# Fetching x by indexed row gathers and adding the last rows to an early stored residual, in a gated cross-attention and expert network

## Chip, cores and metric

One NeuronCore of a Trainium2 chip runs the whole program. The metric is the device time of one execution in microseconds (us). The program is one launch; the host only lays the inputs out.

## The reference, cut to what matters

The residual `x` has 8 batches of 128 rows with 256 columns (1 MB of float32). Four gated blocks are added to it, one after the other, each computed from the layer norm of the `x` of that moment:

```
x = x + jnp.tanh(g_xattn[0]) * _L0_xattn_ref(ctx_2048, ctx_2048, _layernorm(x), L0_xattn_ssm_kernel, L0_xattn_D, 8)   # long convolution
x = x + jnp.tanh(g_ffn[0]) * _L0_ffn_ref(_layernorm(x), ...)                     # 8 experts, top 2, and shared ones
x = x + jnp.tanh(g_xattn[1]) * _L1_xattn_ref(_layernorm(x), ctx_2048, ctx_2048)  # causal attention, 16 heads
x = x + jnp.tanh(g_ffn[1]) * _L1_ffn_ref(_layernorm(x), ...)                     # 32 experts, top 6, and shared ones
return x
```

## The kernel before, in words

The residual lives in the SBUF tile `X`, with one row of each batch in each partition: `X[:, b, :]` are the 128 rows of batch `b`. The instruction streams of the engines are written out by hand, and semaphores alone set the order. T = 1024 rows are worked on in two halves of 512 (`HALF`, batches 0 to 3 and 4 to 7, `HB` = 4).

Start. ScalarE's queue issues the load of `X` as two DMAs of four batches each (L357), which raise `in_x[0]` and `in_x[1]` by 16. SyncE's queue loads the convolution's lags (L215, stored to DRAM and read back as the Toeplitz tiles, L226) and the reversed context `kT` (L219). GpSimd makes the identity `ident` by a memset (L306) and a select (L308), which count in `pool_const`, and then the products of keys and values of the convolution: head 0 in two parts (L323, first part `kv_begun`), head 1, then head h as soon as TensorE has finished head h-2 (`conv_done`). VectorE takes the batch statistics of `X` (L556, one instruction for each batch), aggregates them (L536), runs a chain of small Newton steps for the reciprocal square root (L538 to L549, each waits for the one before), and writes the normed rows `xh` (L561, eight instructions). TensorE waits for `pool_const` of 2 and for `in_x[0]`, then runs three warming matmuls on `X` that nobody reads (`keep_clock`, L901), then convolves head 0 (`convolve`, L915 to L919), transposes the normed rows (L894), and convolves heads 1 to 15. VectorE weighs each result with the transposed queries (`weigh`, L573) and reduces it (`reduce`, L577). When its products are through, GpSimd makes two more constants, splits the first weights of the experts (`first_low`, L339), and clears `KBD`, the tile for the block-diagonal keys (L349).

Middle. The experts of layer 0 and layer 1 run in `experts`: a weight tile is loaded by SyncE (`expert_loads`, L248), split in a high and a low part, and multiplied in three passes (L954 and L974). Between the two layers stands the attention; its last step for batch `b` is VectorE's `add_heads`, which adds the heads to `X[:, b, :]` (L827) and counts in `o_out`, four for each batch, so that 32 means that the last batch has been added. After that, nothing writes `X` until the end. The weight tiles 0 and 1 of layer 1 are issued ahead of `expert_loads(1)` (the lines before L297), and tile 2 is the first that `expert_loads(1)` issues; ScalarE's first use of tile 2 is the cast at L393.

End. TensorE transposes the sum of the experts to rows (`to_rows`, L1049), four pairs of batches, each into a PSUM bank. For each pair, VectorE adds bank times gate to `X` (`add_pair`, L601, `x_new`), and SyncE issues a store of that pair to `out` (L299) and at last waits for all four.

Of the kernel before, what the change touches and what calls it, by code (L numbers as in the profile page):

```python
# [22 lines left out]
U32 = mybir.dt.uint32  # L23
# [3 lines left out]
P = 128  # L27
B, S, D = 8, 128, 256
# [3 lines left out]
NHALF = T // HALF  # L32
HB = HALF // S
# [25 lines left out]
def build(nc, a, out):  # L59
    with ExitStack() as ctx:  # L60
        def sb(name, shape, dt=F32):
            return ctx.enter_context(nc.sbuf_tensor(name, shape, dt))

        def sem(name):
            return ctx.enter_context(nc.semaphore(name))


        X = sb("X", [P, B, D])
        xh = sb("xh", [P, B, D])
# [5 lines left out]
        tgates = sb("tgates", [P, 4])  # L75
        bnst = sb("bnst", [P, B, 6])
        mv = sb("mv", [P, B, 2])
        rstd = sb("rstd", [P, B])
        nt1 = sb("nt1", [P, B])
        nt2 = sb("nt2", [P, B])  # L80
        magic = sb("magic", [P, B], U32)
# [65 lines left out]
        bank = [psum[:, k, :] for k in range(8)]  # L147


        in_x = [sem(f"in_x{h}") for h in range(NHALF)]  # L150
# [2 lines left out]
            ("in_V", "in_gates", "in_small", "in_kbd"))  # L153
        in_lags, lags_ready, lags_out = sem("in_lags"), sem("lags_ready"), sem("lags_out")
        in_toep = [sem(f"in_toep{k}") for k in range(TOEP)]
        pool_const, pool_kbd0 = sem("pool_const"), sem("pool_kbd0")
        dve_step = sem("dve_step")
        act_gates = sem("act_gates")
        norm_ready = sem("norm_ready")
# [7 lines left out]
        x_new = sem("x_new")  # L167
# [9 lines left out]
                             "pt_ready", "pt_out", "pv_ready", "o_out"))  # L177
        c_stats = sem("c_stats")
        comb_rest = sem("comb_rest")
        out_done = sem("out_done")  # L180

        comb_dram = [nc.dram_tensor("comb_rows0", (EXPERTS[0], T), F32, kind="Internal").ap(),
                     nc.dram_tensor("comb_rows1", (ROUTED[1] * P // CHUNK, T), F32, kind="Internal").ap()]
# [29 lines left out]
        @block.sync  # L213
        def _(sp):
            sp.dma_start(lag_rows[:, P:], a["lags"]).then_inc(in_lags, 16)  # L215
            sp.wait_ge(lags_ready, 2)
            sp.dma_start(lag_dram, lag_rows[:, 0:P + D]).then_inc(lags_out, 16)
            for t in range(KT):
                sp.dma_start(kT[:, t], a["ctx_T_rev"][:, t]).then_inc(in_kT[t], 16)  # L219
            sp.wait_ge(lags_out, 16)  # L220


            toeplitz = bass.AP(lag_dram.tensor, lag_dram.offset + 1, [[1, P], [P + D, A_HEADS], [1, D]])

            def load_toep(h, k):
                sp.dma_start(toep[k], toeplitz[:, bass.ds(h, 1), :].rearrange("p o l -> p (o l)")).then_inc(in_toep[k], 16)  # L226

            for k in range(TOEP):
                load_toep(k, k)
            with sp.Fori(1, A_HEADS // TOEP) as i:  # L230
                for k in range(TOEP):
                    sp.wait_ge(conv_done, TOEP * i + (k + 1 - TOEP))
                    load_toep(TOEP * i + k, k)
            sp.wait_ge(pool_kbd0, 1)
            for h in range(TH):
                rows = slice(h * C_HD, (h + 1) * C_HD)
                for t in range(KT):
                    sp.dma_start(KBD[rows, :, t, h, :], a["ctx_T"][t, rows]).then_inc(in_kbd, 16)

            def expert_loads(n):  # L240
                q, R = L[n], ROUTED[n]

                def weights(t, k):
                    if isinstance(t, int) and t < 4:
                        sp.wait_ge(q["first_lo"], (2, 4, 7, 6)[t])
                    if not isinstance(t, int) or t >= 3:
                        sp.wait_ge(q["wlo_d"], t - 2)
                    sp.dma_start(w_raw[:, k, :], a[f"w{n}"][t + 2]).then_inc(w_in[n][k], 16)  # L248

                def combine(r, k):  # L250
                    if n == 0:
                        src = comb_dram[0][r].unsqueeze(0).broadcast_to([P, T])
                        sp.dma_start(cb[k], src).then_inc(c_in[n][k], 16)
                    else:
                        c = P // CHUNK
                        src = comb_dram[1][bass.ds(r * c, c), :].unsqueeze(1).broadcast_to([c, CHUNK, T])
                        sp.dma_start(cb[k], src).then_inc(c_in[n][k], 16)

                for t in range(3):
                    weights(t, t % 2)  # L260
                sp.wait_ge(q["comb_copied"], 2)
                if n == 0:
                    sp.dma_start(comb_dram[0], combT[0:EXPERTS[0], :]).then_inc(q["comb_out"], 16)
                else:
                    rep = HID[1] // CHUNK

                    def store(e0, e1, done):
                        sp.dma_start(comb_dram[1][e0 * rep:e1 * rep].rearrange("(e c) t -> e c t", c=rep),
                                     combT[e0:e1, :].unsqueeze(1).broadcast_to([e1 - e0, rep, T])).then_inc(done, 16)

                    store(0, 2, q["comb_out"])
                sp.wait_ge(q["comb_out"], 16)
                for k in range(2):
                    combine(k, k)
                for t in range(3, SHARED[n]):
                    weights(t, t % 2)

                def routed(i, k):
                    weights(2 * i + (SHARED[n] + k), (SHARED[n] + k) % 2)
                    if n == 1 and isinstance(i, int) and k == 0:  # L280
                        store(2, EXPERTS[1], comb_rest)
                        sp.wait_ge(comb_rest, 16)
                    sp.wait_ge(q["sc_done"], 4 * i + 2 * (k + 1))
                    combine(2 * i + (k + 2), k)

                for k in range(2):
                    routed(0, k)
                with sp.Fori(1, routed_pairs[n] - 1) as i:
                    for k in range(2):
                        routed(i, k)  # L290

            expert_loads(0)
            sp.wait_ge(L[0]["wlo_d"], NT[0] - 3)
            for k in range(2):
                sp.dma_start(w_raw[:, k, :], a["w1"][k]).then_inc(w_in[1][k], 16)
            expert_loads(1)
            for q in range(B // 2):  # L297
                sp.wait_ge(x_new, 8 + q + 1)
                sp.dma_start(out[2 * q:2 * q + 2].rearrange("b s d -> s b d"), X[:, 2 * q:2 * q + 2, :]).then_inc(out_done, 16)  # L299
            sp.wait_ge(out_done, 16 * (B // 2))  # L300


        @block.gpsimd
        def _(pool):
            def diagonal(m, n):
                pool.memset(m[:], 0.0).then_inc(pool_const, 1)  # L306
                pool.wait_ge(pool_const, n)
                pool.affine_select(out=m[:], in_=m[:], compare_op=ALU.not_equal, fill=1.0,  # L308
                                   base=0, pattern=[[-1, P]], channel_multiplier=1).then_inc(pool_const, 1)

            diagonal(ident, 1)


# [21 lines left out]
            def first_low(n, parts):  # L335
                for t, down in parts:
                    k, cols = t % 2, slice(GU, WCOLS) if down else slice(0, GU)
                    pool.wait_ge(L[n]["whi_d" if down else "whi_gu"], t + 1)
                    pool.tensor_tensor(w_lo[k][:, cols], w_raw[:, k, cols], w_hi[k][:, cols].bitcast(F32),  # L339
                                       ALU.subtract).then_inc(L[n]["first_lo"], 1)  # L340
# [8 lines left out]
            pool.memset(KBD[:], 0.0).then_inc(pool_kbd0, 1)  # L349
            first_low(0, FIRST_LOW[4:])  # L350
            first_low(1, FIRST_LOW)


        @block.scalar
        def _(act):
            for h in range(NHALF):
                act.dma_start(X[:, h * HB:(h + 1) * HB, :],  # L357
                              a["x"][h * HB:(h + 1) * HB].rearrange("b s d -> s b d")).then_inc(in_x[h], 16)
            act.dma_start(gates[:], a["gates"].unsqueeze(0).broadcast_to([P, 4])).then_inc(in_gates, 16)
            act.wait_ge(in_toep[1], 16)  # L360
            for k in range(2):
# [144 lines left out]
        def _(dve):  # L506
# [74 lines left out]
            dve.tensor_tensor(lag_rows[:, P:P + 1], lag_rows[:, P:P + 1], lag_rows[:, P + D:], ALU.add).then_inc(lags_ready, 1)  # L581
            for b in range(B):
                if b % HB == 0:
                    dve.wait_ge(in_x[b // HB], 16)
                batch_statistics(b)
            statistics(0, B)
            norm_rows(0, B)
# [10 lines left out]
            def add_pair(q, ready, gate, before):  # L598
                dve.wait_ge(ready, q + 1)
                rows = X[:, 2 * q:2 * q + 2, :].rearrange("p b d -> p (b d)")  # L600
                dve.scalar_tensor_tensor(out=rows, in0=bank[q], scalar=tgates[:, gate:gate + 1], in1=rows,  # L601
                                         op0=ALU.mult, op1=ALU.add).then_inc(x_new, 1)
                if before < 8:
                    dve.wait_ge(x_new, before + q + 1)
                    for b in (2 * q, 2 * q + 1):
                        batch_statistics(b)
# [274 lines left out]
            norm_rows(HB, B)  # L881
            experts(1, 2)
            for q in range(B // 2):
                add_pair(q, L[1]["yT_ready"], 3, 8)


        @block.tensor
        def _(pe):
# [30 lines left out]
                pe.matmul(bank[5 + 2 * k], near, kv1, start=False, stop=True).then_inc(conv_done, 1)  # L919

            pe.wait_ge(pool_const, 2)
            pe.wait_ge(in_x[0], 16)
            keep_clock(3, 0, X[:, 0:2, :].rearrange("p b d -> p (b d)"))
            convolve(0, 0, 16, first=True)
            for h in range(NHALF):
# [275 lines left out]
```

## Time and profile before

| | us |
|---|---|
| two runs, median | 704.42 |
| lower and higher run | 703.95, 704.9 |
| span of the profiled execution, first to last instruction | 701.0 |
| TensorE matmul busy | 659.5 (94%) |
| VectorE busy | 452.2 (65%) |
| ScalarE busy | 255.7 (36%) |
| GpSimd busy | 61.5 (9%) |

The profiled execution's own time is given as its span, 701.0 us; the two timed runs are 3.0 to 3.9 us longer, which is what lies outside of the first and the last instruction. The names PE, DVE, ACT, POOL and SP in the rows are TensorE, VectorE, ScalarE, GpSimd and SyncE; PEld is TensorE's weight load; a "q" behind a name is the engine's instruction queue, where the issue of a DMA is shown. L12 is line 12 of the kernel before.

### The profile page before, as it was taken

How to read it: one execution, taken by the hardware profiler on the slowest of the kernel's cores; microseconds unless marked ns; L12 is line 12 of the kernel's file. 1: busy time of each engine (PE TensorE's matmuls, PEld its weight loads, DVE VectorE, ACT ScalarE, POOL GpSimd, SP SyncE). 2: the span in 40 equal slices, each digit the busy share in tenths (PEclk: the TensorE clock that was granted, in tenths of full speed). 3: DMA queues.
4: the chain of work that ended last, by engine and by line, in shares of the span. 5: the costliest groups of instructions: out<-in, count | busy, mean ns of one | idle time of the engine just before them, and what ended most of it. 6: DMA issues, size and time to landing. Idle time of an engine off the chain costs nothing.

```text
span 701.0 us, 9279 instructions
## 1 busy us (share of the span) xinstructions
PE 659.5 (94%) x2926; PEld 504.2 (72%) x2926; DVE 452.2 (65%) x859; ACT 255.7 (36%) x469; POOL 61.5 (9%) x42
## 2 busy tenths in 40 slices
PE   5999599999979999984999999999999999999997
PEld 2544487888737778763788888888888888888885
DVE  7799854656597787682565665566665556556664
ACT  1200253433335556531333333433433333333332
POOL 3579220000000002010000000000000000000000
PEclk9999899999999999997999999999999999999999
DMA  7210302332100001005455444444444444444431
GB/s 223 86 45 1 80 29 103 107 112 97 46 0 1 0 1 46 2 22 134 138 122 118 112 110 108 109 105 105 107 115 109 111 113 113 109 111 107 105 83 60
DMA packets 23859, 59.68 MB, mean 85 GB/s; under 512 B 2713, under 2 KB 8889, under 8 KB 23713
## 3 DMA queue, kind: packets, MB, share of 16 engines
q1 hardware_dynamic: 21777, 56.44, 32.0%
q10 hardware_dynamic: 2064, 3.01, 1.3%
q8 instruction: 10, 0.16, 0.1%
q14 instruction: 8, 0.07, 0.0%
HBM read 56.90 MB, written 2.55 MB: 85 GB/s over the span
## 4 chain that ended last, share of the span: by engine, by line
PE 80%; DVE 12%; issue 3%; DMA 3%; ACT 2%; DVEq 1%; ACTq 0%
PE psum L954 46%; PE psum L974 21%; PE psum L1102 4%; PE psum L1092 3%; DVE arena L577 3%; PE psum L1115 2%; DVE nt L538 1%; DMA arena<-comb_rows 1%; PE psum L894 1%; PE psum L1091 1%; DMA comb_rows<-arena 1%; DVE bnst L556 1%; DVE arena L815 1%; DVE arena L811 1%; DMA X<-in_x_dram 1%
## 5 line engine op out<-in xcount | busy, mean ns | idle before, releaser
L954 PE MATMUL psum<-xT_hi,w_hi 128*128 128x512 f32 x472 | 188.2, 399 | 13.8 <-DVE arena L716 8.9
L954 PE MATMUL psum<-xT_hi,w_lo 128*128 128x512 f32 x472 | 188.5, 399 | 0.0
L954 PE MATMUL psum<-xT_lo,w_hi 128*128 128x512 f32 x472 | 187.3, 397 | 0.0
L714 DVE TENSOR_TENSOR arena<-arena 128x512 f32<-128x512 f32 x104 | 72.0, 692 | 168.1 <-ACT arena L397 156.5
L397 ACT ACTIVATE arena<-psum 128x512 f32<-128x512 f32 x118 | 70.4, 598 | 229.2 <-PE psum L954 229.2
L954 PEld LDWEIGHTS psum<-xT_hi,w_hi 128*128 128x128 f32 x472 | 89.3, 189 | 36.8 <-issue 12.3
L954 PEld LDWEIGHTS psum<-xT_lo,w_hi 128*128 128x128 f32 x472 | 89.0, 189 | 21.8 <-issue 0.2
L954 PEld LDWEIGHTS psum<-xT_hi,w_lo 128*128 128x128 f32 x472 | 89.1, 189 | 21.2
L402 ACT CAST h_hi<-arena 128x512 fp32r<-128x512 f32 x118 | 72.9, 617 | 75.7 <-DVE arena L716 63.1
L974 PE MATMUL psum<-h_hi,w_hi 128*128 128x512 f32 x236 | 93.1, 394 | 0.0
L974 PE MATMUL psum<-h_lo,w_hi 128*128 128x512 f32 x236 | 93.0, 394 | 0.0
L974 PE MATMUL psum<-h_hi,w_lo 128*128 128x512 f32 x236 | 91.8, 389 | 0.0
L721 DVE TENSOR_TENSOR h_lo<-arena,h_hi 128x512 fp32r<-128x512 f32 x118 | 81.6, 692 | 10.8 <-ACT h_hi L402 6.2
L716 DVE TENSOR_TENSOR arena<-arena,psum 128x512 f32<-128x512 f32 x104 | 71.4, 687 | 3.5
L974 PEld LDWEIGHTS psum<-h_hi,w_hi 128*128 128x128 f32 x236 | 44.3, 188 | 11.0
L974 PEld LDWEIGHTS psum<-h_hi,w_lo 128*128 128x128 f32 x236 | 44.3, 188 | 10.2
L974 PEld LDWEIGHTS psum<-h_lo,w_hi 128*128 128x128 f32 x236 | 44.3, 188 | 9.7
L729 DVE TENSOR_TENSOR w_lo<-w_raw,w_hi 128x512 fp32r<-128x512 f32 x51 | 35.0, 686 | 15.8 <-ACT w_hi L393 15.8
L393 ACT CAST w_hi<-w_raw 128x512 fp32r<-128x512 f32 x55 | 33.9, 616 | 10.4 <-DMA w_raw<-in_w_dram 10.4
L339 POOL TENSOR_TENSOR w_lo<-w_raw,w_hi 128x512 fp32r<-128x512 f32 (+1 forms) x14 | 15.1, 1100 | 218.6 <-ACT w_hi L378 160.2
L1102 PEld LDWEIGHTS psum<-V,arena 128*128 128x128 f32 x256 | 31.2, 192 | 2.9 <-issue 1.6
L1102 PE MATMUL psum<-V,arena 128*128 128x17 f32 (+1 forms) x256 | 31.4, 255 | 1.3 <-ACT arena L481 1.1
(119 smaller groups left out, 598.7 us busy)
## 6 DMA issues: line engine op xcount, KB each, us to landing
arena<-comb_rows SPq DMA_DIRECT2D x52, 512.0 KB, 3.7
w_raw<-in_w_dram SPq DMA_DIRECT2D x57, 384.0 KB, 4.9
arena<-lag_rows_dram SPq DMA_DIRECT2D x16, 128.0 KB, 2.9
comb_rows<-arena SPq DMA_DIRECT2D x1, 1320.0 KB, 14.1
V<-in_ctx_v_dram ACTq DMA_DIRECT2D x1, 1088.0 KB, 7.1
X<-in_x_dram ACTq DMA_DIRECT2D x2, 512.0 KB, 4.1
arena<-in_ctx_T_rev_dram SPq DMA_DIRECT2D x2, 512.0 KB, 6.5
KBD<-in_ctx_T_dram SPq DMA_DIRECT2D x16, 64.0 KB, 2.7
```

The lines of the kernel that those rows point to most:

```text
L393: act.copy(w_hi[k][:, :GU], w_raw[:, k, :GU]).then_inc(q["whi_gu"], 1)
L397: act.activation(sg[:, h * HALF:(h + 1) * HALF], bank[2 * h], ACT.Silu).then_inc(q["silu_done"], 1)
L402: act.copy(h_hi[k][:, cols], hh[:, cols]).then_inc(q["hhi_done"], 1)
L577: dve.tensor_reduce(oA[:, :, bass.ds(h * A_HD, A_HD)], prod[k], AX.X, ALU.add).then_inc(conv_out, 1)
L714: dve.tensor_tensor(hh[:, cols], sg[:, cols], cb[slot][:, cols], ALU.mult).then_inc(q["sc_done"], 1)
L716: dve.tensor_tensor(hh[:, cols], hh[:, cols], bank[2 * h + 1], ALU.mult).then_inc(q["h_done"], 1)
L721: dve.tensor_tensor(h_lo[k][:, cols], hh[:, cols], h_hi[k][:, cols].bitcast(F32), ALU.subtract).then_inc(q["hlo_done"], 1)
L729: dve.tensor_tensor(w_lo[k][:, :GU], w_raw[:, k, :GU], w_hi[k][:, :GU].bitcast(F32), ALU.subtract).then_inc(q["wlo_gu"], 1)
L954: mm = pe.matmul(bank[2 * h + g], wp[:, w], xp[:, c, x], start=m == 0, stop=m == 3 * KT - 1)
L974: mm = pe.matmul(bank[4 + 2 * c + h], wp[:, w], hp[:, x], start=first and m == 0, stop=last and m == 2, skip_group_check=True)
L1092: pe.matmul(bank[j], qc[k][:, t, :], KBD[:, bass.ds(b, 1), t, h:h + HQ, :].rearrange("p o h s -> p (o h s)"), start=False, stop=True).then ...
L1102: mm = pe.matmul(out_bank(b)[:, c:c + C_HD + 1], PTs[j % 2][:, h, :], V[:, bass.ds(b, 1), head, :].rearrange("p o c -> p (o c)"), start=Tr ...
```

## The change

The load of `X` leaves ScalarE's queue. GpSimd first fills a tile `row_of` with the row numbers b*128 + partition, and then issues eight indirect DMAs, one for each batch, that gather the 128 rows named there. This stands ahead of the making of `ident`. The counts that are waited for go from 16 to 16 times 4.

The whole of `X` is stored to `out` by SyncE once `o_out` has reached 32, ahead of `expert_loads(1)`. At the end VectorE no longer adds to `X`: it writes bank times gate to `xh`, and GpSimd issues an accumulating indirect DMA for each batch, which adds these rows to those in `out`.

```
+        row_of = sb("row_of", [P, B], U32)
...
+        x_rows = a["x"].rearrange("b s d -> (b s) d")
+        out_rows = out.rearrange("b s d -> (b s) d")
... SyncE
+            sp.wait_ge(o_out, 4 * B)
+            sp.dma_start(out.rearrange("b s d -> s b d"), X[:]).then_inc(rest_out, 16)
             expert_loads(1)
-            for q in range(B // 2):
-                sp.wait_ge(x_new, 8 + q + 1)
-                sp.dma_start(out[2 * q:2 * q + 2].rearrange("b s d -> s b d"), X[:, 2 * q:2 * q + 2, :]).then_inc(out_done, 16)
-            sp.wait_ge(out_done, 16 * (B // 2))
+            sp.wait_ge(out_done, 16 * B)
... GpSimd, first
+            pool.iota(row_of[:], [[S, B]], base=0, channel_multiplier=1).then_inc(rows_ready, 1)
+            pool.wait_ge(rows_ready, 1)
+            for b in range(B):
+                pool.indirect_dma_start(X[:, b, :], None, x_rows, bass.IndirectOffsetOnAxis(ap=row_of[:, b:b + 1], axis=0)).then_inc(
+                    in_x[b // HB], 16)
             diagonal(ident, 1)
... GpSimd, last
             first_low(1, FIRST_LOW)
+            pool.wait_ge(rest_out, 16)
+            for q in range(B // 2):
+                pool.wait_ge(y_rows, q + 1)
+                for b in (2 * q, 2 * q + 1):
+                    pool.indirect_dma_start(out_rows, bass.IndirectOffsetOnAxis(ap=row_of[:, b:b + 1], axis=0), xh[:, b, :], None,
+                                            compute_op=ALU.add).then_inc(out_done, 16)
... ScalarE
-            for h in range(NHALF):
-                act.dma_start(X[:, h * HB:(h + 1) * HB, :],
-                              a["x"][h * HB:(h + 1) * HB].rearrange("b s d -> s b d")).then_inc(in_x[h], 16)
... VectorE
-                    dve.wait_ge(in_x[b // HB], 16)
+                    dve.wait_ge(in_x[b // HB], 16 * HB)
...
-                add_pair(q, L[1]["yT_ready"], 3, 8)
+                dve.wait_ge(L[1]["yT_ready"], q + 1)
+                dve.tensor_scalar(xh[:, 2 * q:2 * q + 2, :].rearrange("p b d -> p (b d)"), bank[q], tgates[:, 3:4], None,
+                                  ALU.mult).then_inc(y_rows, 1)
... TensorE
-            pe.wait_ge(in_x[0], 16)
+            pe.wait_ge(in_x[0], 16 * HB)
```

## Rows read from the trace of the kernel before

**Rows 1.** The page: its first line, busy time of the engines, the chain by engine.
```profile
span 701.0 us, 9279 instructions
...
PE 659.5 (94%) x2926; PEld 504.2 (72%) x2926; DVE 452.2 (65%) x859; ACT 255.7 (36%) x469; POOL 61.5 (9%) x42
...
PE 80%; DVE 12%; issue 3%; DMA 3%; ACT 2%; DVEq 1%; ACTq 0%
```

**Rows 2.** The chain that ended last, first 32 us: start us, us, what.
```profile
1.24 4.59 DMA X<-in_x_dram
5.85 1.42 DVE bnst L556 x4
7.29 0.65 DVE mv L536 x8
...
8.78 0.18 DVE nt L547
8.98 0.18 DVE rstd L549
...
11.52 1.83 DVE nt L547
...
13.90 2.00 DVE xh L561
...
15.94 3.58 PE psum L894 x15
```

**Rows 3.** Timeline, POOL: start us, us, engine, line, operation.
```profile
1.19 0.29 POOL L308 TENSOR_SCALAR_AFFINE_SELECT ident<-ident 128x128 f32<-128x128 f32 x1 [0.24 <-POOL ident L306]
9.10 1.04 POOL L323 TENSOR_TENSOR arena<-arena 128x512 f32<-128x512 f32 x1 [7.62 <-DMA arena<-in_ctx_T_rev_dram]
10.40 2.92 POOL L323 TENSOR_TENSOR arena<-arena 128x512 f32<-128x512 f32 x2 [0.26 <-DMA arena<-in_ctx_T_rev_dram]
13.85 1.89 POOL L323 TENSOR_TENSOR arena<-arena 128x1024 f32 x1 [0.53 <-PE psum L919]
...
60.76 13.75 POOL L349 MEMSET KBD<- 128x16384 f32 x1
```

**Rows 4.** Timeline, DVE, 13 to 77 us.
```profile
13.58 4.25 DVE L561 TENSOR_SCALAR xh<-X,mv,rstd 128x256 f32<-128x256 f32 x8
...
24.97 1.22 DVE L573 TENSOR_TENSOR arena<-psum,arena 128x1024 f32<-128x1024 f32 x1 [0.48 <-PE psum L919]
...
27.55 1.22 DVE L573 TENSOR_TENSOR arena<-psum,arena 128x1024 f32<-128x1024 f32 x1 [0.23 <-DVE arena L577]
...
66.17 8.36 DVE L538 TENSOR_SCALAR nt<-mv 128x4 f32<-128x4 f32 x1
...
76.74 1.38 DVE L561 TENSOR_SCALAR xh<-X,mv,rstd 128x256 f32<-128x256 f32 x4
```

**Rows 5.** Timeline, PE and ACT's queue, first 12 us.
```profile
0.75 1.02 ACTq L357 DMA_DIRECT2D X<-in_x_dram  x2
...
4.51 5.07 PE L901 MATMUL psum<-X,ident 128*128 128x512 f32 x6 [4.51 <-DMA X<-in_x_dram]
```

**Rows 6.** DMA issues: KB each, median us from issue to landing.
```profile
V<-in_ctx_v_dram ACTq DMA_DIRECT2D x1, 1088.0 KB, 7.1
...
out_dram<-X SPq DMA_DIRECT2D x4, 256.0 KB, 2.2
...
lag_rows_dram<-lag_rows SPq DMA_DIRECT2D x1, 24.0 KB, 5.1
```

**Rows 7.** Timeline around the last batch of the attention, 266 to 296 us.
```profile
266.09 38.57 SPq L248 DMA_DIRECT2D w_raw<-in_w_dram  x3
...
281.19 0.42 DVE L827 TENSOR_TENSOR X<-X,arena 128x256 f32<-128x256 f32 x1
...
295.04 0.61 ACT L393 CAST w_hi<-w_raw 128x512 fp32r<-128x512 f32 x1
```

**Rows 8.** Timeline, the end.
```profile
693.76 1.40 DVE L601 SCALAR_TENSOR_TENSOR X<-psum,tgates,X 128x512 f32<-128x512 f32 x2
...
694.54 4.21 SPq L299 DMA_DIRECT2D out_dram<-X  x4
...
696.93 1.41 DVE L601 SCALAR_TENSOR_TENSOR X<-psum,tgates,X 128x512 f32<-128x512 f32 x2 [1.77 <-PE psum L1049]
```

More of the change, by code:

```diff
@@ L155, in build @@
         in_toep = [sem(f"in_toep{k}") for k in range(TOEP)]
-        pool_const, pool_kbd0 = sem("pool_const"), sem("pool_kbd0")
+        pool_const, pool_kbd0, rows_ready = sem("pool_const"), sem("pool_kbd0"), sem("rows_ready")
         dve_step = sem("dve_step")
@@ L179, in build @@
         comb_rest = sem("comb_rest")
-        out_done = sem("out_done")
+        out_done, rest_out, y_rows = sem("out_done"), sem("rest_out"), sem("y_rows")
+        x_rows = a["x"].rearrange("b s d -> (b s) d")
+        out_rows = out.rearrange("b s d -> (b s) d")
         comb_dram = [nc.dram_tensor("comb_rows0", (EXPERTS[0], T), F32, kind="Internal").ap(),
```

## The prediction

> **What bounds the kernel now.** I read the page first, then the chain that ended last, and then the timelines of the two ends of the run, because the change touches those. TensorE is busy for 94% of 701.0 us and holds 80% of the chain [rows 1]. That says nothing yet of this change: it adds no matmul. It works in two stretches where TensorE waits, at the start and at the end, and there the chain runs through other things.
>
> At the start the chain is [rows 2]: the load of X lands at 5.83, VectorE takes the statistics of the last four batches (1.42), aggregates (0.65), goes through the small Newton steps and writes the normed rows; then TensorE transposes them (from 15.94). The last normed row is written at 13.58 + 4.25 = 17.83 [rows 4]. Here the reader is to see how much of this is no work. The free-running pace is 1.42 for four statistics, 0.70 for the aggregation with its gap, 0.20 for each of twelve small steps (8.78 to 8.98 in [rows 2]) = 2.4, and 2 x 1.38 = 2.76 for eight normed batches (the four at 76.74 in [rows 4]): 7.3 us. From landing to the last row it takes 12.0. The missing 4.7 us are small steps stretched to as much as 1.83 and a row stretched to 2.00 [rows 2], and each stretch ends with a product of GpSimd, at 10.14, 13.32 or 15.74 [rows 3]. The same is seen larger at 66.17, where a step of 128x4 takes 8.36 us and ends when GpSimd's memset of KBD does, at 74.51 [rows 3, 4]. So an instruction of GpSimd holds up VectorE's, and when the two meet is part of the sum.
>
> From 20 us on the convolution goes at VectorE's pace: one head each 2.58 us (24.97 to 27.55) [rows 4]. GpSimd's products and its memset wait for that same progress, so a late start moves all of them alike; nothing there is anchored to the clock and takes the delay up. I therefore count each us by which the normed rows are late as one us at the end.
>
> At the end [rows 8] VectorE finishes the last pair at 696.93 + 1.41 = 698.34, SyncE issues its store, and the span ends at 701.0: 2.66 us after the last work, 2.2 of it the landing [rows 6].
>
> **The change at the start.** Removed: two issues on ScalarE's queue, 1.02 us [rows 5]; what is behind them comes 1 us earlier, and nobody waits for it then. Added on GpSimd, ahead of ident: an iota of 128x8 (0.2, by the select of 128x128 at 0.29 [rows 3]) and a wait for it, so that the first gather starts at about 1.2; then eight gathers of 128 rows each. Their price, c for each, is the unknown of this case: the trace has no DMA issued by GpSimd. Bounds: not below the 0.51 of an issue on ScalarE's queue [rows 5], and not above a whole pass of GpSimd over 128x1024, 1.89 [rows 3]. Between them stand its passes over 128x512, 1.04 [rows 3]. I take c = 1.2, the middle of the two ends and close to that row: the engine has to form 128 separate row transfers, which is more than a fixed issue. A gather's data lands 2.0 us after its issue (by the 2.2 of 256 KB [rows 6]; here 128 KB).
>
> X is complete at 1.2 + 8c + 2.0 = 3.2 + 8c, that is 12.8 instead of 5.83. Behind the gathers on GpSimd wait ident (0.75: memset, gap, select), then the products. TensorE waits for ident: its warming matmuls start at 1.95 + 8c = 11.6 instead of 4.51, take 5.07 [rows 5], and the first convolution some 2.1 (10.84 to the release of GpSimd at about 13), so head 2's product runs on GpSimd from about 9.6 + 8c to 11.5 + 8c. Products of heads 0 and 1 need 4.2 (9.10 to 13.32, [rows 3]) and now run from 1.95 + 8c to 6.1 + 8c.
> VectorE: the statistics end at 4.6 + 8c; steps 3.1 without stalls, plus about 1.2 while the products of heads 0 and 1 still run; normed rows from 8.9 + 8c, 2.76 plus about 1.7 under head 2's product; the last row at 13.3 + 8c. Against 17.83 the start comes later by 8c - 4.5: 5.1 us at c = 1.2. Of the load's own delay of 7.0 us nearly 2 come back, because the products meet fewer of VectorE's steps.
>
> **In the middle.** SyncE now waits until the last batch is added, at 281.61, before it issues the store of X and then weight tile 2, which before went out at 266.09 [rows 7]. Queued behind that wait are tiles 2 and 3. Tile 2 is first used at 295.04 (ACT L393, [rows 7]). The 1 MB store ahead of it is like V's 1088 KB, 7.1 us [rows 6]; put one behind the other, with 3.1 for a weight tile, tile 2 lands at 281.7 + 7.1 + 3.1 = 291.9. Slack is 3.1 us, so I price this at 0; if the cover were gone, each us over it would be a us. The lower end of this term is 0 as well, since an earlier tile helps nobody. GpSimd's wait for the store has nothing urgent behind it, as it comes 400 us before the first scatter.
>
> **At the end.** VectorE's four instructions lose the read of X but keep 512 columns from PSUM; I keep their 0.7. SyncE's issues go. GpSimd issues two scatters for each pair; the first can start at about 694.6 [rows 8]. Four need 4c, and the third pair is ready at 697.6, so with c above 0.75 there is no gap: the eighth issue ends at 694.6 + 8c. Then it lands. A plain store of 256 KB takes 2.2 [rows 6]; an accumulating one must read first. Bounds 2.2 and 5.1 (the 24 KB store beside other traffic, [rows 6]); I take 2.5, nearest to the store of the same tensor. The end is at 697.1 + 8c = 706.7 instead of 701.0: 8c - 3.9 = 5.7 us.
>
> **Sum.** 16c - 8.4 = 10.8 us on a span of 701.0, so 711.8; added to the median of 704.42, which lies 3.4 above the span, 715.2 us, slower by 1.5%. Two per cent of 704.42, about what a measurement of this kernel can tell from no change, is 14.1 us, and is reached at c = 1.41.
> The row above shows GpSimd's memset holding up a VectorE step to 8.36 us [rows 3, 4]. The Trainium skill, "SBUF — State Buffer", section "SBUF: two separate sides", states the reverse for a DMA issued from GpSimd: its descriptors can't be written while VectorE holds the shared port. No run here shows that yet; it is a rival below.
> The Trainium skill, "DMA: Bandwidth & Descriptors", section "Specifications", gives about 1 us to the first byte on GpSimd's path; taken as an estimate of c, the sum would be 7.6 us and the time 712. The sum above doesn't use it.
>
> **Rivals.**
> (a) The issue is dear. GpSimd's work at 1.89 for each gather and scatter: 16 x 1.89 - 8.4 = 21.8, 726.2 us. For it: GpSimd is slow in every row here, 1.04 for what VectorE does in less. Against: 128 rows of indices are few elements. It decides against me from c = 1.41 on.
> (b) The issue is cheap, and the engines collide less: not slower. With c = 0.5 the gathers end at 5.2 and X is there at 7.2, 1.4 late. Before, the context loads stood behind 1 MB of X and landed at 9.10 and 10.40 [rows 3]; spread out gathers let them land earlier, GpSimd's products of heads 0 and 1 finish before VectorE's steps are far, and most of the 4.7 us of stalls go: 7.2 + 7.3 + 1 = 15.5 against 17.83, so -2.3. At the end 698.34 + 2c + 2.2 = 701.5, +0.5. Sum -1.8, 702.6 us. For it: 0.51 for an issue elsewhere. Against: that queue hands over one descriptor of a regular pattern, and here each row has its own address. It decides below c = 0.6.
> (c) VectorE's instructions hold up GpSimd's forming of the transfers, the reverse of the stalls seen. What meets: four statistics instructions in the window of gathers 5 to 8 (4 x 0.41) and two of VectorE's at the end (1.4): 3.0 on top of the forecast, 718.2 us. Against: little of VectorE's work is in these windows.
> (d) The store of X delays tile 2 beyond 295.04. If the accumulated load took twice my 10.2 us, tile 2 would be 7 us late: 722 us. Against it: no other traffic between 282 and 296.
> (e) The gathers aren't on the path (the first matmuls need only the context): then the end alone counts, +5.7, 710.1 us. Against: the chain of [rows 2] runs through X.
>
> **How the numbers follow.** Forecast (c from 0.8 to 1.4, 709 to 718 us): 0.50. (a) 0.27, (b) 0.11, (c) 0.07, (d) 0.02, (e) 0.03. The range leaves out the far part of (a) and most of (b): c = 0.6 gives 705.6, rounded down to 705, and c = 1.9 with a landing of up to 5 gives 729. Slower by over 2%: (a), (d) and half of (c), 0.33. Faster by over 2% would need 14 us, more than both ends hold of waiting: 0.01. The rest, 0.66, is within 2%.
>
> **What would show it.** In the profile after: GpSimd's queue with eight gathers from about 1.2, each some 1.2 apart; ident's select near 11.5; the warming matmuls right after; first normed row near 18.5 and the last near 23; convolution heads still 2.58 apart; 715 at the end if everything between is only shifted. ACT L393's first cast of tile 2 with no wait for its DMA. At the end eight scatters back to back from 694.6 plus the shift, and 2.5 us from the last issue to the end. Wrong if the gathers' spacing is outside 0.8 to 1.4, if TensorE's wait for ident is over later than the normed rows are, or if the time between 30 and 690 has changed.

## The result, and the profile after

The changed kernel takes 717.12 us (717.03 and 717.2) against 704.42: ratio 1.0181, 95% interval 1.0162 to 1.02, slower by 12.7 us. The profiled execution took 717.03 with a span of 714.9, 13.9 above the span shown of before. The two differences don't match because executions of the kernel before spread from 702.1 to 705.3 in the runs further down, and the profiled one, with a span of 701.0, was a short one. In those runs 1.8 us lie outside of the span of the kernel before, and 2.1 here, not the 3.0 to 3.9 that its two timed runs suggested, since these were other executions than the profiled one. Positions below are compared between the two profiled executions.

First the start. The timeline of GpSimd (start us, us, engine, line, operation), changed kernel:

```profile
0.85 0.13 POOL L313 IOTA row_of<- 128x8 uint32 x1 [0.40 <-POOLq L1203]
1.67 1.14 POOL L316 DMA_INDIRECT X<-in_x_dram,row_of  x1 [0.69 <-POOL row_of L313]
3.12 0.97 POOL L316 DMA_INDIRECT X<-in_x_dram,row_of  x1 [0.30 <-issue]
...
10.69 0.95 POOL L316 DMA_INDIRECT X<-in_x_dram,row_of  x1 [0.30 <-issue]
...
12.02 0.29 POOL L310 TENSOR_SCALAR_AFFINE_SELECT ident<-ident 128x128 f32<-128x128 f32 x1 [0.17 <-POOL ident L308]
12.28 3.88 POOL L330 TENSOR_TENSOR arena<-arena 128x512 f32<-128x512 f32 x3
19.82 2.05 POOL L330 TENSOR_TENSOR arena<-arena 128x1024 f32 x1 [3.65 <-PE psum L931]
...
67.25 13.77 POOL L356 MEMSET KBD<- 128x16384 f32 x1
```

A gather keeps GpSimd 0.95 us and the next starts 0.30 later: 1.26 from one to the next (1.45 behind the first). The first needs 0.69 from the end of the row numbers. The chain of the changed kernel goes on with the landing of the last one:

```profile
10.69 4.47 DMA X<-in_x_dram,row_of
15.18 1.42 DVE bnst L566 x4
16.62 0.65 DVE mv L546 x8
17.29 0.18 DVE nt L548
```

X is complete at 15.16, against 5.83 [rows 2]. VectorE's timeline has the normed rows:

```profile
19.71 4.25 DVE L571 TENSOR_SCALAR xh<-X,mv,rstd 128x256 f32<-128x256 f32 x8
...
286.78 0.42 DVE L837 TENSOR_TENSOR X<-X,arena 128x256 f32<-128x256 f32 x1
...
695.66 1.41 DVE L895 TENSOR_SCALAR xh<-psum,tgates 128x512 f32<-128x512 f32 x2
...
698.82 1.41 DVE L895 TENSOR_SCALAR xh<-psum,tgates 128x512 f32<-128x512 f32 x2 [1.76 <-PE psum L1061]
```

The last row is there at 23.96, 6.13 later than at 17.83 [rows 4]. The memset of KBD starts 6.49 later [rows 3], the last batch of the attention is added 5.59 later [rows 7], but the first of the last four instructions starts only 1.90 later (695.66 against 693.76, [rows 8]). Something between 287 and 695 gave 3.7 us back. The chain shows where; first the kernel before, then the changed one, the same stretch:

```profile
404.30 2.76 PE psum L974 x12
407.06 5.61 PE psum L954 x24
412.68 2.76 PE psum L974 x12
```

```profile
409.36 2.77 PE psum L986 x12
412.13 5.51 PE psum L966 x24
417.64 2.77 PE psum L986 x12
```

The 24 gate and up matmuls of a weight tile take 5.51 instead of 5.61 us, tile after tile. The diff touches neither the operands that they name nor their waits.

The end, GpSimd's timeline of the changed kernel:

```profile
697.25 1.63 POOL L363 DMA_INDIRECT out_dram<-xh,row_of  x1 [387.41 <-DVE xh L895]
699.19 1.56 POOL L363 DMA_INDIRECT out_dram<-xh,row_of  x1 [0.30 <-issue]
...
710.34 1.55 POOL L363 DMA_INDIRECT out_dram<-xh,row_of  x1 [0.30 <-issue]
```

Scatters start 1.87 apart, not 1.26. The eighth ends at 711.89 and the span 3.0 later. From the first of the last instructions to the end it is 19.24 us (714.9 - 695.66) against 7.24 (701.0 - 693.76): 12.0 more. So the 13.9 are 6.1 at the start, 12.0 at the end, and 4.2 given back between.

The DMA view lists the time from issue to landing; the early store of X lands in 5.4 us. The weight tile behind it is issued at 287.70 and cast at 300.58 (ScalarE's timeline), directly behind the instruction before it, so nobody waited for the store:

```profile
out_dram<-X SPq DMA_DIRECT2D x1, 1024.0 KB, 5.4
...
X<-in_x_dram,row_of POOLq DMA_INDIRECT x8, 4.9
out_dram<-xh,row_of POOLq DMA_INDIRECT x8, 3.7
```

```profile
287.70 22.50 SPq L251 DMA_DIRECT2D w_raw<-in_w_dram  x3
```

```profile
300.05 0.62 ACT L412 CAST h_hi<-arena 128x512 fp32r<-128x512 f32 x1 [0.76 <-DVE arena L719]
300.58 0.62 ACT L403 CAST w_hi<-w_raw 128x512 fp32r<-128x512 f32 x1
```

### The profile page after: what moved, and what is told of

Its sections match the earlier page's. It is cut to its first block, busy times and chain, and to the rows that moved or that the text cites. A ratio compares the mean times of both kernels' runs of the same rounds, so it can differ in the third digit from the quotient of the medians.

```text
span 714.9 us, 9284 instructions
## 1 busy us (share of the span) xinstructions
PE 655.3 (92%) x2918; PEld 505.3 (71%) x2926; DVE 449.1 (63%) x859; ACT 255.7 (36%) x469; POOL 82.0 (11%) x59
## 4 chain that ended last, share of the span: by engine, by line
PE 75%; DVE 13%; issue 4%; POOL 3%; DMA 2%; ACT 2%; DVEq 0%; POOLq 0%
PE psum L966 44%; PE psum L986 21%; PE psum L1104 3%; PE psum L1114 3%; DVE arena L587 3%; POOL out_dram L363 2%; PE psum L1127 1%; DVE nt L548 1%; DVE arena L825 1%; DVE arena L821 1%; DMA arena<-comb_rows 1%; POOL X L316 1%; PE psum L906 1%; DMA comb_rows<-arena 1%; DVE bnst L566 1%
## 5 line engine op out<-in xcount | busy, mean ns | idle before, releaser
L966 PE MATMUL psum<-xT_hi,w_lo 128*128 128x512 f32 x472 | 186.2, 394 | 0.0
L966 PE MATMUL psum<-xT_lo,w_hi 128*128 128x512 f32 x472 | 184.8, 392 | 0.0
L363 POOL DMA_INDIRECT out_dram<-xh,row_of x8 | 12.5, 1562 | 389.5 <-DVE xh L895 387.4
L986 PEld LDWEIGHTS psum<-h_hi,w_lo 128*128 128x128 f32 x236 | 44.3, 188 | 10.8
L1104 PE MATMUL psum<-KBD,arena 128*128 128x512 f32 (+1 forms) x64 | 33.8, 610 | 0.5
```

Of the source, the lines that this page charges most:

```text
L363: pool.indirect_dma_start(out_rows, bass.IndirectOffsetOnAxis(ap=row_of[:, b:b + 1], axis=0), xh[:, b, :], None, compute_op=ALU.add).then_ ...
L966: mm = pe.matmul(bank[2 * h + g], wp[:, w], xp[:, c, x], start=m == 0, stop=m == 3 * KT - 1)
L986: mm = pe.matmul(bank[4 + 2 * c + h], wp[:, w], hp[:, x], start=first and m == 0, stop=last and m == 2, skip_group_check=True)
L1104: pe.matmul(bank[j], qc[k][:, t, :], KBD[:, bass.ds(b, 1), t, h:h + HQ, :].rearrange("p o h s -> p (o h s)"), start=False, stop=True).then ...
```

## Experiments

Each time is a median of at least four executions beside the kernel before on the same chip, which took 703.3, 703.7 and 704.5 in the three groups. The changed kernel itself was timed only once, beside the 704.42, so a difference to its 717.12 crosses groups and can be wrong by a microsecond or more; where that matters, the ratios to the kernel before are compared.

**Where do the 4.2 us in the middle come from?** The change puts a tile of 32 bytes per partition, row_of, in the midst of the others, and all that are allocated later lie 32 bytes higher. Among them are w_hi and w_lo, the weight tiles, h_hi and h_lo, the inputs of the down projection, w_raw and the arena, but not the xT tiles ahead of it, which the gate and up matmuls multiply with the weights. Theory A says that this is the gain.

The kernel before, with nothing but such a tile:

```
         rstd = sb("rstd", [P, B])
+        pad = sb("pad", [P, B], U32)
```

> The kernel before with one unused tile of 32 bytes per partition where the change puts row_of, so that every tile after it lies 32 bytes higher; no instruction differs. Theory A (the shorter loop of the experts in the changed kernel, 8.28 instead of 8.38 us, comes from where the tiles lie): gate-up blocks of 24 matmuls at 5.51 instead of 5.61 us, and the whole time 3.5 to 4.5 us shorter, about 700.3. Rival B (it comes from the gathers or the early store, or is the chance of one execution): 704.4, blocks at 5.61.

Measured: 698.63, ratio 0.9934 (0.9914 to 0.9955), 4.65 us faster than before; faster than both kernels, and it computes the reference in full. The blocks in its chain:

```profile
405.74 5.51 PE psum L955 x24
411.25 2.77 PE psum L975 x12
```

The converse is the changed kernel with row_of allocated behind the arena:

```
-        row_of = sb("row_of", [P, B], U32)
...
         arena = sb("arena", [P, ARENA])
+        row_of = sb("row_of", [P, B], U32)
```

> The changed kernel with row_of allocated as the last tile, so that all others lie where they do in the kernel before; no instruction differs from the changed kernel. Theory A (place of the tiles): the blocks go back to 5.61 us and the time rises from 717.1 by 3.5 to 4.5, to about 721. Rival B: stays at 717.1 with blocks at 5.51.

Measured: 722.26, ratio 1.026 (1.0235 to 1.0285), blocks of 5.61. Rival B is out in both directions. The rise over the changed kernel, 5.1 us, is more than the 3.5 to 4.5 expected, but it crosses groups. This is what the gathers and scatters really cost: 19.0 us.

Which distance is it? In the next three kernels the pad is moved or doubled, in the kernel before.

```
         h_lo = [sb(f"h_lo{k}", [P, T], F32R) for k in range(2)]
+        pad = sb("pad", [P, B], U32)
         w_hi = [sb(f"w_hi{k}", [P, WCOLS], F32R) for k in range(2)]
```

> The kernel before with the unused 32 bytes just ahead of the weight tiles w_hi and w_lo, so that these and the arena move and h_hi, h_lo and w_raw do not. Theory A1 (where the weight tiles lie against the unmoved xT decides): gate-up blocks at 5.51 us and about 698.6 to 699. Rival A2 (it is the place of w_raw or the h tiles): 703.3 with blocks at 5.61.

Measured: 699.78, ratio 0.9948 (0.9926 to 0.9969); blocks of 5.49. Here the weights moved against h too, and the down blocks went from 2.76 to 2.81:

```profile
405.18 2.81 PE psum L975 x12
407.98 5.49 PE psum L955 x24
```

```
         xh = sb("xh", [P, B, D])
+        pad = sb("pad", [P, B], U32)
         xT_hi = sb("xT_hi", [P, KT, T], F32R)
```

> The kernel before with the unused 32 bytes ahead of xT_hi, so that xT, h, the weight tiles and the arena all move together. Theory A (the distance between the xT tiles and the weight tiles decides): distance unchanged, blocks at 5.61 and the time near 703.5. Rival B (the absolute place of the weight tiles decides): blocks at 5.49 to 5.51, 698.6 to 700.

Measured: 703.41, ratio 0.9986 (0.9973 to 0.9999), blocks of 5.61. The weights lie at the same address as in the fast kernel, and it is slow: not their own place counts but their place relative to xT.

```
         rstd = sb("rstd", [P, B])
+        pad = sb("pad", [P, 2 * B], U32)
```

> The kernel before with 64 unused bytes where the change puts row_of's 32. Theory A with a period of 64 bytes: blocks back at 5.61 and 703.5. Rival (any shift helps, or more shift helps more): 5.51 or less, 698.6 or less.

Measured: 702.64, ratio 0.9981 (0.9967 to 0.9996), blocks of 5.60. With 64 bytes the gain in the blocks is gone, so in the three distances tried (0, 32, 64) only 32 shortens these matmuls. The 1.8 us by which the median is still lower are more than 0.01 for each of 59 blocks, and no run explains them.

**The two ends by themselves.** Each has row_of behind the arena, so that the place of the tiles is that of before. The gathers alone, with the end of the kernel before:

```
+            pool.iota(...)
+            ... eight indirect gathers, as in the change
             diagonal(ident, 1)
```

> The start of the change alone (eight gathers, row_of allocated last); the end is that of the kernel before. Theory: the start costs what the trace shows for the last normed row, 6.1 us, nothing gives it back: 710.5. Rival (the middle absorbs part of it, as POOL's memset or the expert loads are bound by something else): under 708.5.

Measured: 707.96, ratio 1.0064 (1.0041 to 1.0087): 4.7 us (5.0 at the last row of its profile), less than the 6.1 expected and below the rival's 708.5, but not for the rival's reason. Its last row is written at 22.82; the chain, and TensorE's granted clock in 5 us windows (last three numbers: clock, DMA share, GB/s), show the rest. First this kernel, then the changed one with row_of last:

```profile
23.64 0.86 PE psum L920 x2
24.50 0.86 PE psum L921 x2
```

```profile
25.00:30.00 5.00, 5.00 (x13) 2.17 (x12) 3.84 (x4) 0.96 (x3) 2.91 (x2) 1.00 0.11 27
```

```profile
24.53 1.71 PE psum L927 x2
26.24 1.45 PE psum L928 x2
```

```profile
25.00:30.00 5.00, 5.00 (x10) 2.14 (x9) 2.64 (x3) 1.80 (x5) 1.26 (x1) 0.77 0.02 6
```

In the second, TensorE was at 1.2 instead of 2.4 GHz for a stretch right behind its wait for the normed rows, and two steps of 0.86 took 1.71 and 1.45: 1.4 us on the path. In the first it was not. The last row was also 0.6 us earlier (22.82 against 23.46). Together that is about the 2.1 us by which the two ends alone (4.7 + 12.2 = 16.9) fall short of both (19.0), a difference that the three intervals, each some 1.5 us to either side, don't hold by themselves. The profiles do agree on the clock's price: from the last normed row to GpSimd's memset of KBD it is 42.0 to 42.1 us in the three without the low stretch (this one, scatter_no_add, loads_later), and 43.3 to 43.7 in the three with it (the changed kernel, after_rows_last, ident_first).

The early store and the scatters alone, with X fetched by the two plain DMAs:

> The early store and the end of the change alone (row_of allocated last, made after ident); X is fetched by two plain DMAs as before. Theory: eight issues of 1.86 us and a landing of 3.0 put the end 12 us later than before, the early store costs nothing: about 715 to 716.5 (704.4 + 12, less up to 1.2 by which the time outside of the span was smaller in the changed kernel). Rival (the early store delays the weights of layer 1 and the tail is only part of it): span before the first transposed rows longer than in the kernel before by over 1 us.

Measured: 715.45, ratio 1.0171 (1.0151 to 1.0192), 12.2 us. From the end of the last addition to X (282.73) to the first of the last instructions (694.75) it is 412.0 us, and 412.2 in the kernel before: the early store costs nothing there. Its first cast of weight tile 2, at 296.14, stands directly behind the cast before it as well. The whole price stands at the end.

**What is dear in an issue?** The changed kernel, its 16 indirect DMAs made plain ones of the same queue:

```
-                pool.indirect_dma_start(X[:, b, :], None, x_rows, ...)
+                pool.dma_start(X[:, b, :], a["x"][b])
...
-                    pool.indirect_dma_start(out_rows, ..., xh[:, b, :], None, compute_op=ALU.add)
+                    pool.dma_start(out[b], xh[:, b, :], accum_op=ALU.add)
```

> The changed kernel with GpSimd's eight gathers and eight scatters as plain DMAs of the same batches from the same queue, the last eight accumulating. Theory (what costs is that the issuing is GpSimd's, whatever the pattern): issues 0.9 to 1.2 us apart at the start and 1.5 to 1.9 at the end, time within 3 us of 717.1. Rival (the price is that of the index lists): issues at about 0.5 us, and the time near 698.6 + 3 = 702.

Measured: 707.7, ratio 1.0067 (1.0043 to 1.009), 9.4 us less than the changed kernel (8.0 by the ratios). Neither theory holds in full: issues shrank to what the timeline gives as sums over eight,

```profile
1.42 4.49 POOL L316 DMA_DIRECT2D X<-in_x_dram  x8 [0.43 <-POOL row_of L313]
...
693.37 7.18 POOL L362 DMA_DIRECT2D out_dram<-xh  x8 [387.08 <-DVE xh L893]
```

that is 0.56 for a plain load and 0.90 for a plain accumulating store. But X, all issued by 5.91, landed only at 12.01:

```profile
5.33 6.68 DMA X<-in_x_dram
```

Before, X was issued from 0.75 on [rows 5], ahead of the context's 1 MB at 2.97. Here the context was issued at 3.46, in the midst of X's eight issues, and from 6 to 9 us the 16 DMA engines were busy for 97% of the time. The Trainium skill, "DMA: Bandwidth & Descriptors", section "Issuing engines are not separate DMA queues", says that transfers of all issuing engines interleave on the same DMA engines; by that rule the landing at 12.01 is no surprise.

Against pad_only, which has the same place of the tiles and no gathers or scatters, this kernel is still 8 us (by the spans) to 9 us (by the medians) slower: the last normed row is written at 20.86, 3.0 later than in the kernel before, and from the first of the last four instructions to the end it is 12.4 us instead of 7.24.

The changed kernel, with VectorE adding to X and the scatters only writing its rows:

```
-                                            compute_op=ALU.add
...
-                dve.tensor_scalar(xh..., bank[q], tgates[:, 3:4], None, ALU.mult)
+                add_pair(q, L[1]["yT_ready"], 3, 8)
```

> The changed kernel with VectorE adding to X as before, and the eight indirect scatters writing X's rows without accumulating. Theory A (the accumulation is what makes a scatter dearer than a gather, 1.86 against 1.26 us apart): issues 1.26 apart, so the end comes 8 x 0.6 = 4.8 us earlier and the landing falls from 3.0 to about 2.2: 711.5. Rival B (the direction to DRAM makes it): issues 1.86 apart, 716.5.

Measured: 709.98, ratio 1.0098 (1.0073 to 1.0123), 7.1 less than the changed kernel (5.8 by the ratios, 6.8 by the spans). Theory A:

```profile
699.71 0.96 POOL L363 DMA_INDIRECT out_dram<-X,row_of  x1 [0.30 <-issue]
...
704.76 0.96 POOL L363 DMA_INDIRECT out_dram<-X,row_of  x1 [0.30 <-issue]
```

1.26 apart, as the gathers, and 2.4 from the last issue to the end instead of 3.0. That is 4.8 + 0.6 us; the memset of KBD, which closes the start, was also 1.5 us earlier (65.78), again without the low clock behind the normed rows. So the 1.87 of a scatter can be taken as 0.56 for the plain issue, 0.70 for the list of rows and 0.6 for the accumulation. The parts don't simply add up, though: on a plain DMA the accumulation costs only 0.34 (0.90 against 0.56).

**What holds the start?** Ident ahead of the gathers:

```
+            diagonal(ident, 1)
             pool.iota(...)
             ... eight gathers
-            diagonal(ident, 1)
```

> The changed kernel with the identity made ahead of the row numbers and gathers instead of behind them; the gathers start about 0.8 us later. Theory: X is bound by the last gather's landing (15.2 us), so with the gathers 0.8 us later the normed rows are 0.8 us later, and of this nothing is given back except what the earlier matmuls of TensorE save: 717 to 718. Rival: TensorE's wait for the identity (12.4 us) and GpSimd's product of head 2 under the normed rows are what counts, and with the warming matmuls starting at the first gathers' landing the time falls by 1 to 2: 715.5.

Measured: 717.67, ratio 1.0199 (1.0169 to 1.023), no better than the changed kernel. The first gather started 0.4 us later (2.06), not 0.8, and the last normed row came 0.4 later. TensorE's wait for ident was no bound. And with ScalarE's loads of weights and V held back until X is there:

```
+            act.wait_ge(in_x[1], 16 * HB)
             act.wait_ge(in_toep[1], 16)
```

> The changed kernel in which ScalarE's queue holds back its loads of the first weight tiles, the router weights and V until all of X has landed. Theory (the last gather lands 4.5 us after its issue begins, against 3.0 at the least in this kernel, because these loads run beside it): in_x[1] complete by 14.2 instead of 15.2, the first normed row about 1 us earlier, 716. Rival (the landing is late because of the context and Toeplitz loads, or is the software queue's own): in_x[1] at 15.2 and 717.1.

Measured: 715.03, ratio 1.0156 (1.0128 to 1.0184), 2.1 us less. The interval reaches over the changed kernel's 1.0181, so the time alone doesn't tell them apart. In the profile X was complete 1.1 us earlier, as the theory has it:

```profile
10.69 3.38 DMA X<-in_x_dram,row_of
```

But the theory isn't shown by it. Gather_only has the same gathers and the loads not held back (weights issued from 12.13, against 14.09 here), and its last gather landed as fast:

```profile
10.55 3.44 DMA X<-in_x_dram,row_of
```

With the loads beside it, this step took 3.44, 3.98, 4.36, 4.47 and 4.50 us in five profiles (gather_only, after_rows_last, scatter_no_add, the changed kernel, ident_first). So 3.38 lies at the edge of what occurs anyway, and why it varies stays open. The other microsecond goes with the clock: this profile has no low stretch between 20 and 30 us (1.00), the changed kernel's has one (0.83), and gather_only's has none either.

## Why the prediction was right, and where it wasn't

The forecast was 715.2, slower by 10.8; measured 717.12, slower by 12.7. The total came out near by luck. The span was to be 711.8 and was 714.9, because the start was 1.0 and the end 6.3 us dearer than forecast while 4.2 us came back in the middle, of which the forecast knew nothing; and 2.1 instead of 3.4 us lay outside of the span. With the tiles left in place (after_rows_last, 722.26) the time would have been above the forecast's own 709 to 718.

- **Start: 5.1 forecast, 6.1 in the profile.** The chain ran as foreseen, and c was 1.26 for 1.2. The landing was mis-sized: 3.5 us after the last issue ended instead of 2.0 (2.5 to 3.6 in the five profiles named above), and the first gather started at 1.67 instead of 1.2. The stall of VectorE's small steps under GpSimd's products, 1.2 in the forecast, did not come (steps 0.20 apart from 17.91): they began after the products of heads 0 and 1 had ended at 16.16. The one under head 2's product did come (4.25 for eight batches, GpSimd at 19.82).
- **End: 5.7 forecast, 12.0 measured. This is the step that failed.** It took one price c for gather and scatter, and left the accumulation to the landing alone. An accumulating scatter costs 1.87, so the eight issues took 14.6 us (697.25 to 711.89) instead of 9.6: 5.0 us were missing. The landing was 3.0 for 2.5, and from the end of the first pair (about 696.4) to the first scatter at 697.25 it was 0.85 instead of 0.14. Together that is 6.2 of the 6.3 us. Measured by its own formula, rival (a), the dear issue, held for the scatters (1.89 in its price) and not for the gathers. After_rows_last, 19.0 us slower with nothing else than the change's own work, lies beyond the 2% that (a) stood for.
- **Between: nothing forecast, 4.2 given back.** The prediction itself named this as a sign of being wrong: "if the time between 30 and 690 has changed". It has. The diff's first line, a tile of 32 bytes, was read as a declaration and not as a move of the weight tiles. Pad_only has the gain without the change, after_rows_last the change without the gain.
- **(b), the cheap issue,** has 0.56 for a plain issue in its favour, but not for an indirect one; and plain_pool shows that even so X lands late, the start is 3.0 us longer and the end 5.2.
- **(c), VectorE holding up GpSimd.** VectorE's statistics began at 12.35, after the last gather's issue ended at 11.64, so they never met. In ident_first they did: the first statistics at 11.74 ran beside the last gather (11.08), which took 0.95 like the others. The scatter that ran beside VectorE's last two instructions took 1.56, those alone 1.55 or 1.56. The Trainium skill, "SBUF — State Buffer", section "SBUF: two separate sides", tells of such blocking by VectorE instructions that take the shared port. The instructions that met an issue here, a statistics pass and reads from PSUM, held none up; whether another kind would, no run shows.
- **(d)** did not happen, by scatter_only and by the cast at 300.58. **(e)** fell with gather_only, which is slower by 4.7.

Open: why matmuls whose weights lie 32 bytes further from the moving tile start 0.230 instead of 0.234 us apart. The runs show that the relative place decides, not the mechanism, and xT was never moved alone. Pad_only's 4.65 is also less than 59 tiles x 0.095 = 5.6. Its profile gains 1.0 us over the 12 tiles and the attention up to the last addition to X, and 4.0 over the 47 tiles behind; 0.5 was lost again before the memset of KBD (61.29 against 60.76).

The shift has a companion. In all seven profiles in which the weights lie 32 bytes further, the granted clock is low at the entry of the attention (0.66 to 0.94 in 5 us windows between 200 and 215 us; pad_only 0.66 from 200 to 205), and in none of the six others, where it is 1.00 throughout. By the 1.0 us just named, where 12 x 0.095 = 1.1 were due, it cost at most a few tenths there.

## What to carry to other kernels

Count a DMA issued by GpSimd as time of that engine, by kind, and multiply by their number where the path runs through it; eight at the very end of a kernel cost eight issues and a landing, here 12 us more than four plain stores behind their pairs. A new tile, however small, moves all that are allocated after it: when an untouched stretch changes its pace, compare with a kernel that has the tile alone, before giving the credit or the blame to the change. Moving a first load to a later slot can cost more than its issue: in plain_pool the eight issues were over at 5.91, but X landed at 12.01 instead of 5.83, among the context's transfers. And before one profile of a variant is taken as proof, look at how far the same stretch varies in the others: the last gather's landing took 3.4 to 4.5 us with nothing changed beside it.

## What the runs showed of the hardware that was not expected

- An indirect DMA of 128 rows of 1 KB holds GpSimd 1.26 us from one to the next, an accumulating one 1.87; plain ones of the same bytes 0.56 and 0.90. Before the first of a row of indirect ones 0.5 to 0.85 us pass from the end of the instruction that it waits for.
- 24 matmuls of 128x512 in three passes take 5.60 to 5.61 us with the weights 0 or 64 bytes further from the moving operand than in the kernel before, and 5.49 to 5.51 with 32. The 12 down matmuls went the other way when their weights moved 32 bytes against h: 2.81 instead of 2.76.
- After TensorE's wait for the normed rows, its granted clock was in some executions at 1.2 GHz for a few microseconds of the convolution and in others not, with the same instructions there; where that fell on the path it cost 1.3 to 1.7 us. Executions of the kernel before, all alike in code, lie between 702.1 and 705.3.
